# Latent attention: four banks for the transposed scores, shared with the turned maxima and the turned results

## The edit

The transposed scores get four banks in place of three, and the bank of its own for what is turned is gone. The turned maxima and the turned results take banks of the same ring, each in the place that it has in TensorE's order. The list `uses` holds that order, and `wait_free` waits for whoever used the bank four uses earlier. VectorE gets a wait of `keep_o` on its own earlier results, and two waits of `turn_o` and two of `turn_maxima` go. The scores keep their three banks.

```diff
@@ -404,7 +404,7 @@
     CONT = VD - 1
     SCALE = 48 ** -0.5
     MAX_ROW = 48
-    LANES = 3
+    S_LANES, T_LANES = 3, 4
 
     S_CHUNKS = [(qt, c) for qt in range(TILES) for c in range(qt // PER + 1)]
     T_CHUNKS = [(kt, c) for kt in range(TILES) for c in range(kt // PER, TILES // PER)]
@@ -433,10 +433,9 @@
         pT = [[[sb(f"pT{e}{c}{j}", [P, CHUNK]) for j in range(2)] for c in range(2)] for e in range(2)]
         oT = sb("oT", [P, CHUNK])
         rec = sb("rec", [P, PER, 4])
-        s_bank = [pb(f"s{j}") for j in range(LANES)]
-        t_bank = [pb(f"t{j}") for j in range(LANES)]
+        s_bank = [pb(f"s{j}") for j in range(S_LANES)]
+        t_bank = [pb(f"t{j}") for j in range(T_LANES)]
         o_bank = pb("o")
-        turn_bank = pb("turn")
 
         const_in, zeroed = sem("const_in"), sem("zeroed")
         s_full, t_full = [sem(f"s_full{e}") for e in range(2)], [sem(f"t_full{e}") for e in range(2)]
@@ -481,6 +480,16 @@
                 if 0 <= d < STEPS and d % N == N - 1:
                     pair_done(d // N)
 
+        uses = []
+        steps(lambda it, n: None,
+              lambda it, n: uses.extend(("scores", 2 * (it * N + n) + e) for e in range(2)), lambda it, kt: None,
+              lambda it: uses.append(("maxima", it)), lambda it: uses.append(("o", it)))
+        place = {use: j for j, use in enumerate(uses)}
+
+        def ring_bank(kind, count):
+
+            return t_bank[place[kind, count] % T_LANES]
+
         block = ctx.enter_context(nc.Block())
 
         @block.sync
@@ -498,24 +507,33 @@
 
         @block.tensor
         def _(pe):
+            def wait_free(kind, count):
+                at = place[kind, count] - T_LANES
+                if at < 0:
+                    return
+                kind, count = uses[at]
+                if kind == "scores":
+                    pe.wait_ge(exp_done, count + 1)
+                elif kind == "maxima":
+                    pe.wait_ge(max_copied, count + 1)
+                else:
+                    pe.wait_ge(o_kept, 2 * (count + 1))
+
             def scores(it, n):
                 i = it * N + n
                 qt, _ = S_CHUNKS[n]
                 first, width = seen(n)
                 for e in range(2):
                     h, rows = 2 * i + e, slice(64 * e, 64 * e + 64)
-                    if h >= LANES:
-                        pe.wait_ge(s_drained, h - LANES + 1)
-                    nc.tensor.matmul(s_bank[h % LANES][:, 0:width], qT_all[rows, it, qt * P:(qt + 1) * P],
+                    if h >= S_LANES:
+                        pe.wait_ge(s_drained, h - S_LANES + 1)
+                    nc.tensor.matmul(s_bank[h % S_LANES][:, 0:width], qT_all[rows, it, qt * P:(qt + 1) * P],
                                      kT_all[rows, it, first:first + width], start=True, stop=True).then_inc(s_full[e], 1)
 
             def turn_maxima(it):
                 pe.wait_ge(halves_joined, it + 1)
-                if it >= 1:
-                    pe.wait_ge(max_copied, it)
-                if it >= 2:
-                    pe.wait_ge(o_kept, 2 * (it - 1))
-                nc.tensor.transpose(turn_bank[:, 0:P], minus_max[it % 2][:, :], ident[:, :]).then_inc(max_turned, 1)
+                wait_free("maxima", it)
+                nc.tensor.transpose(ring_bank("maxima", it)[:, 0:P], minus_max[it % 2][:, :], ident[:, :]).then_inc(max_turned, 1)
 
             def scores_T(it, n):
                 i = it * N + n
@@ -525,9 +543,8 @@
                     pe.wait_ge(max_in, 32 * TILES * (it + 1))
                 for e in range(2):
                     h, rows = 2 * i + e, slice(64 * e, 64 * e + 64)
-                    if h >= LANES:
-                        pe.wait_ge(exp_done, h - LANES + 1)
-                    nc.tensor.matmul(t_bank[h % LANES][:, 0:width], kT_all[rows, it, kt * P:(kt + 1) * P],
+                    wait_free("scores", h)
+                    nc.tensor.matmul(ring_bank("scores", h)[:, 0:width], kT_all[rows, it, kt * P:(kt + 1) * P],
                                      qT_all[rows, it, first:first + width], start=True, stop=True).then_inc(t_full[e], 1)
 
             def weigh(it, kt):
@@ -547,11 +564,9 @@
 
             def turn_o(it):
                 pe.wait_ge(oT_copied, it + 1)
-                pe.wait_ge(max_copied, min(it + 2, ITERS))
-                if it:
-                    pe.wait_ge(o_kept, 2 * it)
+                wait_free("o", it)
                 for a in range(PER):
-                    last = nc.tensor.transpose(turn_bank[:, a * P:(a + 1) * P], oT[:, a * P:(a + 1) * P], ident[:, :])
+                    last = nc.tensor.transpose(ring_bank("o", it)[:, a * P:(a + 1) * P], oT[:, a * P:(a + 1) * P], ident[:, :])
                 last.then_inc(o_turned, 1)
 
             pe.wait_ge(const_in, 32)
@@ -567,7 +582,7 @@
                 if n == 0 and it >= 2:
                     dve.wait_ge(max_turned, it - 1)
                 for e in range(2):
-                    own = s_bank[(2 * i + e) % LANES][:, width - P:width]
+                    own = s_bank[(2 * i + e) % S_LANES][:, width - P:width]
                     dve.wait_ge(s_full[e], i + 1)
                     if own_block(n):
                         nc.vector.tensor_tensor(own, own, causal[:, :], ALU.add).then_inc(masked, 1)
@@ -576,7 +591,7 @@
                         dve.wait_ge(masked, 2 * own_blocks_up_to(i) - 1 + e)
                     to = minus_max[it % 2][:, e * TILES + qt:e * TILES + qt + 1] if own_block(n) else \
                         first_half[it % 2][:, e, qt - PER:qt - PER + 1]
-                    nc.vector.reduce_max(to, s_bank[(2 * i + e) % LANES][:, 0:width], AX, negate=True)\
+                    nc.vector.reduce_max(to, s_bank[(2 * i + e) % S_LANES][:, 0:width], AX, negate=True)\
                         .then_inc(s_drained, 1)
                 if n == N - 1:
                     late = minus_max[it % 2][:, 0:2 * TILES].rearrange("p (e q) -> p e q", e=2)[:, :, PER:TILES]
@@ -584,8 +599,10 @@
                     nc.vector.tensor_tensor(late, late, first_half[it % 2][:, :, :], ALU.min).then_inc(halves_joined, 1)
 
             def keep_o(it):
-                got = turn_bank[:, :].rearrange("p (a s d) -> p a s d", a=PER, s=4)
+                got = ring_bank("o", it)[:, :].rearrange("p (a s d) -> p a s d", a=PER, s=4)
                 dve.wait_ge(o_turned, it + 1)
+                if it:
+                    dve.wait_ge(o_kept, 2 * it)
                 nc.vector.reciprocal(rec[:, :, :].unsqueeze(3), got[:, :, :, CONT:VD]).then_inc(rec_ready, 1)
                 dve.wait_ge(rec_ready, it + 1)
                 for c in range(2):
@@ -615,14 +632,14 @@
                 for e in range(2):
                     act.wait_ge(t_full[e], i + 1)
                     nc.scalar.activation(pT[e][c][k % 2][:, first - c * CHUNK:CHUNK],
-                                         t_bank[(2 * i + e) % LANES][:, 0:width], ACT.Exp, scale=SCALE)\
+                                         ring_bank("scores", 2 * i + e)[:, 0:width], ACT.Exp, scale=SCALE)\
                         .then_inc(exp_done, 1)
 
             def copy_maxima(it):
                 act.wait_ge(max_turned, it + 1)
                 if it >= 2:
                     act.wait_ge(max_in, 32 * TILES * (it - 1))
-                nc.scalar.copy(max_rows[it % 2][:, :], turn_bank[0:2 * TILES, 0:P]).then_inc(max_copied, 1)
+                nc.scalar.copy(max_rows[it % 2][:, :], ring_bank("maxima", it)[0:2 * TILES, 0:P]).then_inc(max_copied, 1)
 
             def copy_oT(it, kt):
                 if kt < TILES - 1:
```

## What the kernel has to compute

```python
q = jnp.concatenate([q_content, q_rope], axis=-1)
k = jnp.concatenate([k_content, k_rope], axis=-1)
scale = 1.0 / jnp.sqrt(jnp.float32(q.shape[-1]))
scores = jnp.einsum('bhqd,bhkd->bhqk', q, k) * scale
causal = jnp.tril(jnp.ones((Tx, Tx), dtype=bool))
scores = jnp.where(causal[None, None], scores, jnp.float32(-jnp.inf))
attn = jax.nn.softmax(scores, axis=-1)
out = jnp.einsum('bhqk,bhkd->bhqd', attn, v)
```

## Baseline

| | |
|---|---|
| median of three runs | 4884.73 us (4882.49 to 4889.33) |
| profiled execution: its own time, its span | 4884.8 us, 4883.1 us |
| mean granted TensorE clock | 0.956 |
| 500 to 625 us: TensorE / VectorE / ScalarE busy | 123.02 / 72.47 / 49.98 us, clock 1.00 |
| 375 to 500 us: the same | 122.95 / 73.12 / 49.20 us, clock 1.00 |
| 250 to 375 us: the same | 109.96 / 69.80 / 31.63 us, clock 0.81 |
| one pair of heads in the steady part | 27.88 us (469.91 to 497.79 us) |

### One profiled run, no edit

The page is one execution under the profiler, slowest core; times in us unless marked ns, Lnnn a source line. Parts: engine busy times, 40 slices in busy tenths (PEclk is TensorE's granted clock), DMA queues, the critical chain, the costliest instruction groups (busy, mean ns, idle before and its releaser), DMA issues. The chain is left out here.

```text
span 4883.1 us, 95063 instructions
## 1 busy us (share of the span) xinstructions
PE 4472.3 (92%) x29952; PEld 2937.4 (60%) x29952; DVE 3163.2 (65%) x5591; ACT 2649.5 (54%) x7286; POOL 1906.8 (39%) x1604
## 2 busy tenths in 40 slices
PE   4689995999999999999999999999999688885999
PEld 2444442666666666666666666666666466663666
DVE  4455553777777777777777777777777466664222
ACT  1224342677767776777677767776777333332222
POOL 1001112555555554555555545555555133331000
PEclk9789997999999999999999999999999889896999
DMA  0000003111121112111211121112111200000000
GB/s 18 0 2 1 1 1 133 30 33 33 33 91 31 32 32 87 33 33 33 92 33 33 33 87 32 31 33 66 33 33 31 93 25 13 13 9 21 5 6 6
DMA packets 142250, 169.92 MB, mean 35 GB/s; under 512 B 34215, under 2 KB 123930, under 8 KB 140252
## 3 DMA queue, kind: packets, MB, share of 16 engines
q1 hardware_dynamic: 141404, 168.44, 12.1%
q0 software_dynamic: 768, 0.53, 0.0%
HBM read 99.01 MB, written 20.99 MB: 25 GB/s over the span
## 5 line engine op out<-in xcount | busy, mean ns | idle before, releaser
L1130 PE MATMUL lt_a<-lt_wqkv,lt_xsT 128*128 (+1 forms) x2304 | 1109.0, 605 | 2.6 <-ACT lt_xsT L1343 2.6
L1633 POOL TENSOR_TENSOR lt_turn_s<-lt_raw,lt_rot_s 128x512 f32<-128x512 f32 x384 | 661.5, 1743 | 1051.4 <-DVE lt_ss L1473 1051.4
L1381 ACT ACTIVATE lt_sm<-lt_sm,lt_minus_max 128x128 f32<-128x128 f32 x1536 | 594.3, 396 | 1.1
L1130 PEld LDWEIGHTS lt_a<-lt_wqkv,lt_xsT 128*128 128x128 f32 x2304 | 403.0, 191 | 313.6 <-issue 298.3
L1638 POOL TENSOR_TENSOR lt_rn<-lt_ss,lt_minus_half 128x16 f32<-128x16 f32 x192 | 560.1, 2917 | 0.0
L1130 PE MATMUL lt_o<-lt_w,lt_yT 128*128 128x341 f32 x1536 | 480.2, 456 | 15.3 <-ACT lt_yT L1402 15.3
L1351 ACT ACTIVATE lt_raw<-lt_a 128x512 f32<-128x512 f32 x384 | 228.2, 594 | 449.3 <-PE lt_a L1130 446.5
L1471 DVE TENSOR_REDUCE lt_ss<-lt_turn_s 128x16 f32<-128x1024 f32 x192 | 233.5, 1216 | 309.3 <-issue 167.5
L1130 PEld LDWEIGHTS lt_o<-lt_w,lt_yT 128*128 128x128 f32 x1536 | 287.5, 193 | 177.1 <-issue 47.7
L1130 PE MATMUL lt_o<-lt_wo,lt_oT 128*128 128x256 f32 x1536 | 347.2, 379 | 0.0
L1481 DVE TENSOR_TENSOR lt_turn_c<-lt_raw,lt_rot_c 128x1024 f32<-128x1024 f32 x192 | 335.4, 1747 | 0.0
(11 more groups left out here) (265 smaller groups left out, 8939.7 us busy)
## 6 DMA issues: line engine op xcount, KB each, us to landing
lt_v_back<-lt_v SPq DMA_DIRECT2D x192, 256.0 KB, 2.9
lt_wqkv<-in_ffn_wqkv SPq DMA_DIRECT2D x6, 3072.0 KB, 14.5
lt_xs<-tower_rows SPq DMA_DIRECT2D x192, 64.0 KB, 1.8
lt_x<-tower_rows SPq DMA_DIRECT2D x96, 128.0 KB, 2.0
tower_rows<-lt_out_tile SPq DMA_DIRECT2D x96, 128.0 KB, 1.7
lt_w<-in_ffn_w SPq DMA_DIRECT2D x6, 1364.0 KB
lt_trig<-in_trig SPq DMA_DIRECT2D x48, 128.0 KB, 2.1
lt_wo<-in_ffn_wo SPq DMA_DIRECT2D x6, 1024.0 KB, 5.5
```

Source lines behind the costliest of these rows:

```text
L1130: return nc.tensor.matmul(out, lhsT, rhs, start=start, stop=stop)
L1381: last = nc.scalar.activation(tile, tile, ACT.Exp, bias=minus_max[b][:, r, e, i:i + 1], accum_out=total[:, r, e, i:i + 1])
L1633: last = nc.gpsimd.tensor_tensor(turn_s[:, half, :, first:first + H2], raw[b][:, half, :, other:other + H2], rot_s[:, half, first:first + ...
```

## On the chip

The changed kernel takes 4872.89 us (median, 4868.86 to 4875.56, 15 runs) against 4883.77 us of the kernel before on the same chip (4878.56 to 4889.33, 15 runs).

A forecast was written before the change was run, and what follows sets the result against it. TensorE, in order, was taken to bound the attention, waiting mostly for VectorE's score-bank drain. Of 16 x 0.54 = 8.6 us it kept 7 us (some 0.45 a pair), perhaps a little more: 4877.5 us, between 4866 and 4887.

The forecast's parts named there:

- two places of a pair: Transposed groups, 128-wide at 477.33 us and 512-wide at 481.73 us, held by an exponential: 0.32 + 0.22 = 0.54 us a pair.
- the drain of the score banks by VectorE: TensorE's main wait in the attention, 39.6 us in 400 us, unchanged; met sooner, it leaves some 0.45 us a pair.
- one steady pair by sixteen: Saving of 0.54 us for each pair of heads, 16 x 0.54 = 8.6 us if all shortens the stage; 7 us kept.
- the second place: The 512-wide transposed group at 481.73 us: 1.35 us beside an exponential against 1.13 us undisturbed, 0.22 us to gain.
- a change within 0.2%: Outcome for the whole kernel's time: within 0.2% of the kernel before, chance 0.56.
- faster by over 0.2%: Outcome for the whole kernel's time: more than 0.2% below the kernel before, chance 0.38.
- The cost of sharing: Two new ring users cost little: maxima take one bank for one step; turned results are read within about 1.5 us.
- The way to the slow side: VectorE, in its line of maxima, reads turned results late; 0.8 us more each, about 4897 us; slower by over 0.2%: 0.06.
- the drain of the transposed banks: Wait of TensorE's weight loads for the exponentials in the attention: 8.0 us in 15 places, about one for each pair.

## Looking back

### Why the prediction was right, and in what it was not

**The main cause, shown.** The prediction said that the fourth bank lets the transposed scores of a pair's second head start without waiting for the exponential of the first head one step earlier, and that this happens in two places of a pair, behind short groups of scores. That is what made the kernel faster, from 4883.77 to 4872.89 us. With four banks and the old wait put back at every step the kernel took 4885.98 us, against 4884.00 of the kernel before on the same chip, and a pair took 27.89 us as before the change, not 27.40. With the old wait back at only these two of the twelve transposed steps (the second and the last) a pair took 27.88 us; with it back at the other ten, 27.40 us. So the two steps carry the whole gain of the steady pairs.

**The size of the two places.** The prediction read them as 0.32 and 0.22 us long; they gave 0.32 and 0.33. The second was too small because a 512-wide group of 1.13 us had been taken for an undisturbed one, and without the wait it takes 1.02 us in that place. The step that missed is the choice of the row to compare with.

**What is given back.** The prediction kept 0.45 of 0.54 us a pair, since TensorE would meet the drain of the score banks by VectorE sooner. The amount was near (27.88 to 27.40 is 0.48 us), but the reason was wrong. The score banks took nothing back; the transfers of the maxima did. Sixteen of them are issued for each pair, one behind the other, in 9.98 us, and the first transposed step of the pair needs the last of them. Before the change the last one landed in time, in the common pair 0.25 us before the matmul was due. Afterwards TensorE reaches that step 0.32 us earlier and has to wait there, which costs 0.16 us. Holding the last step of a pair back again cost only 0.16 us a pair, although that group became 0.32 us longer. With the sixteen transfers joined to two a pair took 27.24 us with four banks and 27.89 with three: 0.65 us, all of 0.32 + 0.33. In the whole program the change is then worth 15.05 us (4874.74 to 4859.69) and not 10.9. From the first turned result of the attention to the last it is worth 15.3 us and not 9.8; of the 5.4 us more, 2.4 lie in the first 13 distances between turned results and 3.0 in the pair before the last, where TensorE no longer stops for the transfers. On joining small transfers the Trainium skill, in "DMA: Bandwidth & Descriptors", section "Rules for kernel authors", advises "Coalesce into one large transfer" for many small ones; the runs agree, with 8.2 us less for the kernel before (4882.92 to 4874.74 us, ratio 0.9985, interval 0.9976 to 0.9995) and some 12.3 us less for the changed one (23.2 us below the kernel before with two transfers, 10.9 us below it with sixteen).

**What was left out.** The prediction multiplied one steady pair by sixteen. The last two pairs are of another kind, since scores of a later pair stand between few of their transposed steps or none. They gained 1.01 and 3.16 us, 4.2 of the 10.3 us that the attention gained up to its last turned result; the pairs before them gained 6.2. In the last pair the old wait cost time at other steps too: with it back at ten steps but not at the two, that pair took 16.22 us, as against 13.52 in the changed kernel and 16.68 before, and with it back at the two alone 14.07 us. At 0.45 us each the prediction had counted 0.9 us for these two pairs, 3.3 us too little, and 6.3 us for the other fourteen, which gave 6.2. That the fourteen came out so near is in part luck: two errors stand against each other in it, the second place read 0.11 us too short and a loss put down to the wrong engine. The forecast of 4877.5 us was 4.6 us too high, 1.0 us of which is the higher median that it started from (4884.73, not 4883.77 us); its range of 4866 to 4887 held the time. It gave most of its chance, 0.56, to a change within 0.2%, and 0.38 to "faster by over 0.2%"; the measured 0.22% has an interval of 0.14 to 0.30%, on both sides of that border.

**The cost of sharing.** The prediction said that the maxima and the turned results take their turns in the ring nearly for nothing. The kernel with four shared banks and the old waits bears it out: ratio 0.9997 to the kernel before, interval 0.9987 to 1.0007. The way to the slow side, a turned result read late by VectorE that holds the ring in every pair, did not happen: the two steady pairs, 27.88 us before and 27.89 us in that kernel, leave it 0.01 us. In the changed kernel VectorE had read a turned result 1.47 us after its turning began (485.01 to 486.48 us), and weight loads waited for such a reading once between 375 and 760 us, for 0.2 us. By the order of the ring, though, a bank that is lent out is missing: in the step behind a turned tile (steps 4 and 7 of a pair's transposed steps 0 to 11) the second head still waits for the first head's exponential one step earlier. The two steps that carry the gain, 1 and 11, lie elsewhere.

**The row that did not bound it.** The prediction introduced the drain of the transposed banks as 8.0 us of weight loads held back in 400 us. After the change that row reads 10.0 us, with the time lower. The gain was in the duration of merged groups of matmuls and not in that row. It adds up the idle time of the unit that loads weights, whether TensorE's matmuls have to wait for it or not. At one first transposed step of the kernel before, for example, the loads were held for 0.41 us by a transfer, and the matmul behind them began on time.

### What to carry to other kernels

A further bank in a ring pays where the producer comes back to it before the consumer of one use less has finished; find these places by laying the same shape's groups side by side in the timeline, step by step through a period, and not in the total of a wait. Then ask at each gain what the engine reaches sooner: here a chain of sixteen small transfers, ready just in time before, took back a quarter of each pair's gain (0.16 of 0.65 us), and joining them brought another 12.3 us or so. Where TensorE stopped for some microseconds, count more than the stop: ahead of the last pair it cost 0.8 and 1.6 us beyond its own length, with the clock at half behind it. Count the first and the last period apart, as they lack the work that hides the waits in the others.

### What the runs showed of the hardware that was not expected

Small transfers are slow to issue one by one: in the kernel before one issue by SyncE took a median of 0.589 us for 0.5 KB, and 16 of them 9.98 us, while in the changed kernel with two transfers one of 4 KB took a median of 0.628 us and two 1.30 us. From the issue of a small one to its landing it took a median of 1.7 us (1.6 to 3.2). One issue in a while takes longer: in the changed kernel the sixteen of one pair took 10.69 us,

```profile
381.96 10.69 SPq L504 DMA_DIRECT2D qT_all<-ma_max_rows  x16
...
391.36 1.29 SPq L504 DMA_DIRECT2D qT_all<-ma_max_rows  x1
```

which is 0.71 us more, and TensorE stood still for 0.60 us until they had landed, so that this pair took 28.10 us (373.86 to 401.96), 0.70 us more than the common one:

```profile
373.86 0.66 PE L569 MATMUL ma_t<-ma_ident,ma_oT 128*128 128x128 f32 x4
...
393.84 1.13 PE L547 MATMUL ma_t<-qT_all,kT_all 64*128 64x512 f32 x4 [0.60 <-DMA qT_all<-ma_max_rows]
...
401.96 0.66 PE L569 MATMUL ma_t<-ma_ident,ma_oT 128*128 128x128 f32 x4
```

With two transfers no pair of the first 13 was longer than 27.89 us in the kernel before, and 27.61 us was the longest in the changed one. What makes a single issue take 1.29 us was not tried.

The last pairs show the chain once more. In the changed kernel TensorE had nothing to do for 4.82 us until the last maxima had landed, where it was 2.63 us before: there the fourth bank let it arrive earlier at a time set by the transfers alone. With two transfers this stop is gone from both kernels; the fifteenth of the sixteen pairs, which holds the stop, fell from 26.36 to 19.90 us in the changed one and from 27.37 to 23.90 us in the kernel before. That is 1.6 and 0.8 us more than the stop itself. TensorE's granted clock goes with this: behind each such stop it was at 0.50, the lower of its two levels (1.2 GHz and not 2.4), for a while, and with no stop it stayed at 1.00. The rows give the stretch, TensorE's busy time in it and, third from the right, the mean clock (the first two stretches hold some time at 1.00); first the kernel before, then the changed one, then the one with four banks and the old waits, and last the kernel before with two transfers:

```profile
732.00:736.00 4.00, 3.76 (x11) 1.44 (x12) 0.00 (x0) 1.08 (x2) 0.29 (x1) 0.60 0.00 0
```

```profile
725.00:729.00 4.00, 2.95 (x8) 0.65 (x8) 0.00 (x0) 0.00 (x0) 0.00 (x0) 0.63 0.00 0
```

```profile
735.00:743.00 8.00, 8.00 (x21) 2.78 (x22) 0.00 (x0) 2.95 (x6) 0.58 (x2) 0.50 0.00 0
```

```profile
727.00:735.00 8.00, 8.00 (x36) 2.52 (x32) 0.00 (x0) 5.25 (x11) 1.71 (x6) 1.00 0.00 0
```

How long it stays low differs. Microsecond by microsecond the clock is back at 1.00 from 737 us in the kernel before, 4.8 us after the matmuls resumed at 732.24 us, and from 745 us in the third kernel, 10.2 us after they resumed at 734.83 us. Its stop was about as long (2.74 us), but its fifteenth pair took 29.93 us where the kernel before took 27.37. What decides the length was not tried. Part of the spread between executions of one kernel may lie here.
